# Layer 0 of all batches first, 512 columns wide, with its result parked in DRAM

## The edit

Layer 0 of all eight batches is done first, in four duos of two batches, so that one weight tile meets 512 columns. Its sums are split into high and low parts and stored to a DRAM scratch tensor `x1`; layer 1 loads them from there batch by batch. The down-projection of the next duo is issued matmul by matmul between the products of two layer-0 tiles. SBUF regions of layer 0 are used again by layers 1 to 3; the ring of raw weight tiles grows from 6 to 8 and the rings of split tiles from 2 to 4. The loop over batches is unrolled.

```diff
+DUOS = BATCHES // 2
+COLS = 2 * TOKENS
-TT = TOKENS // P
+TT = COLS // P
-RING = 6
+RAW_RING = 8
+RING = 4
+    x1 = nc.dram_tensor("x1", [BATCHES, P, 2, KT, TOKENS], F32, kind="Internal").ap()
...
+            def store_x1(n, i):
+                g = OT * n + i
+                sp.wait_ge(x1_lo_ready, g + 1)
+                for b in range(2):
+                    sp.dma_start(x1[2 * n + b, :, :, i, :],
+                                 x1_stage[:, g % 2, :, b * TOKENS:(b + 1) * TOKENS].bitcast(F32)).then_inc(x1_stored[g % 2], 16)
...
+            def load_in1(t):
...
+                sp.dma_start(in1[t % 2][:, :, :, :].rearrange("p h k c -> p (h k c)").bitcast(F32),
+                             x1[t].rearrange("p h k c -> p (h k c)")).then_inc(in1_landed[t % 2], 16)
...
+            def base0_high(n, i):
...
+                for k in range(KT):
+                    product(bank[i % 4], [(w0_hi[:, i, k, :], in0[n % 2][:, 0, k, :]),
+                                          (w0_hi[:, i, k, :], in0[n % 2][:, 1, k, :])], k == 0, False)
...
+            def base0_low(n, i):
...
+                product(bank[i % 4], [(w0_lo[:, i, k, :], in0[n % 2][:, 0, k, :]) for k in range(KT)], False, False)
...
+            def down_step(n, m):
+
+                k, s = m // TT, m % TT
...
+                product(bank[4 + s][:, 0:2 * HL],
+                        [(in0[n % 2][:, 0, k, tok], awr[:, k, :, :].rearrange("p a c -> p (a c)"))], k == 0, k == KT - 1)
+                product(bank[4 + s][:, 0:HL], [(in0[n % 2][:, 1, k, tok], awr[:, k, 0, :])],
+                        False, k == KT - 1, down_done if s == TT - 1 and k == KT - 1 else None)
...
+            def base0_beside_down(n, i, half):
...
+                m = 16 * half
+                for j in range(3 * KT):
+                    k, part = (j // 2, j % 2) if j < 2 * KT else (j - 2 * KT, 2)
+                    weights = w0_lo if part == 2 else w0_hi
+                    product(bank[i % 4], [(weights[:, i, k, :], in0[n % 2][:, 1 if part == 1 else 0, k, :])],
+                            j == 0, False)
+                    if j % 3 != 2:
+                        down_step(n + 1, m)
+                        m += 1
...
+            for n in range(DUOS):
+                for i in range(4 if n == 0 else 0, OT):
+                    if i in (4, 5) and n + 1 < DUOS:
+                        base0_beside_down(n, i, i - 4)
+                    else:
+                        base0(n, i)
+                    up0(n, i)
+                if n + 1 < DUOS:
+                    turn(n + 1)
+
+            for q, (layer, t, i) in enumerate(TILES):
+                if layer == 1:
+                    layer1(q, t, i)
+                else:
+                    layer2(q, t, i)
+                if q in AFTER_L2:
+                    layer3_rank(AFTER_L2[q])
+                if q - 1 in AFTER_L2:
+                    layer3_up(AFTER_L2[q - 1])
```

More of the change, by code:

```diff
@@ L70, with tile_order @@
 AX_X = mybir.AxisListType.X
[L73 to L78, removed]
-GATE_STEPS = 22
-WARM_UP = 24
+RAW_RING = 8
+RING = 4
+GATE_STEPS = 22
+def tile_order():
+    order = [(1, 0, i) for i in range(OT)]
+    for t in range(BATCHES):
+        if t + 1 < BATCHES:
+            order += [(1, t + 1, 0), (1, t + 1, 1), (1, t + 1, 2)]
+            for i in range(5):
+                order += [(2, t, i), (1, t + 1, i + 3)]
+            order += [(2, t, 5), (2, t, 6), (2, t, 7)]
+        else:
+            order += [(2, t, i) for i in range(OT)]
+    return order
@@ L83, in cond_resid_kernel, with l1_bank, l2_bank @@
+TILES = tile_order()
+PLACE = {tile: q for q, tile in enumerate(TILES)}
+L1_TILES_TO = [sum(x[0] == 1 for x in TILES[:q + 1]) for q in range(len(TILES))]
+AFTER_L2 = {PLACE[2, t, OT - 1] + 1: t for t in range(BATCHES - 1)}
+def l1_bank(t, i):
+    return 4 + (PAIRS * t + i // 2) % 3
+def l2_bank(t, i):
+    return ([4, 5, 0, 1] if t == BATCHES - 1 else [0, 1, 2, 3])[i // 2]
 def cond_resid_kernel(nc, x, lang_ids, coeff, ids, mask, w0, wr, a0, b0, w1, bias1, w2, a3, b3, out):
+    x1 = nc.dram_tensor("x1", [BATCHES, P, 2, KT, TOKENS], F32, kind="Internal").ap()
@@ L84, in cond_resid_kernel, with region, placed @@
     ctx = ExitStack()
     with ctx:
+        top = [1152]
+        def region(size):
+            at = top[0]
+            top[0] += size
+            return at
+        def placed(at, name, shape, dt):
+            return nc.alloc_sbuf_tensor_at(name, shape, dt, offset=at)
         def sb(name, shape, dt=F32):
-            return ctx.enter_context(nc.sbuf_tensor(name, shape, dt))
+            size = 4
+            for n in shape[1:]:
+                size *= n
+            return placed(region((size + 31) // 32 * 32), name, shape, dt)
@@ L102, in cond_resid_kernel @@
[L102 to L113, removed]
+        KB = 1024
@@ new lines, in cond_resid_kernel @@
+        at_w0_hi, at_w0_lo = region(32 * KB), region(32 * KB)
+        at_in0 = [region(32 * KB), region(32 * KB)]
+        at_raw_x = region(16 * KB)
+        at_lora = region(17 * KB)
+        at_in1 = region(16 * KB)
+        w0_hi = placed(at_w0_hi, "w0_hi", [P, OT, KT, P], F32R)
+        w0_lo = placed(at_w0_lo, "w0_lo", [P, OT, KT, P], F32R)
+        in0 = [placed(at_in0[s], f"in0_{s}", [P, 2, KT, COLS], F32R) for s in range(2)]
+        w0_raw = placed(at_in0[1], "w0_raw", [P, OT, KT, P], F32)
@@ L125, in cond_resid_kernel @@
         stat = sb("stat", [P, 8, TT])
+        w1_full = placed(at_w0_hi, "w1_full", [P, OT, KT, P], F32)
+        raw = placed(at_w0_lo, "raw", [P, RAW_RING, KT, P], F32)
+        hi_ring = placed(at_in0[0], "hi_ring", [P, RING, KT, P], F32R)
+        lo_ring = placed(at_in0[0] + 16 * KB, "lo_ring", [P, RING, KT, P], F32R)
+        in1 = [placed((at_in1, at_lora)[s], f"in1_{s}", [P, 2, KT, TOKENS], F32R) for s in range(2)]
+        in2 = [placed(at_in0[1] + s * 16 * KB, f"in2_{s}", [P, 2, KT, TOKENS], F32R) for s in range(2)]
+        in3 = placed(at_raw_x, "in3", [P, 2, KT, TOKENS], F32R)
         a3_raw = sb("a3_raw", [ROWS3, D])
@@ L154, in cond_resid_kernel @@
[L154 to L159, removed]
+        down_hi, down_lo = sums[:, 4:4 + TT, 0:HL], sums[:, 4:4 + TT, HL:2 * HL]
+        gatedT_ps = bank[4]
+        rank_ps = bank[7][0:ROWS3, 0:TOKENS]
+        x_landed = [sem(f"x_landed{c}") for c in range(QUARTERS)]
+        w0_landed = [sem(f"w0_landed{i}") for i in range(OT)]
@@ L192, in cond_resid_kernel @@
         block = ctx.enter_context(nc.Block())
[L194 to L208, removed]
+        flat = "p k c -> p (k c)"
@@ new lines, in load_flat @@
+            def load_flat(dst, src, landed):
+                sp.dma_start(dst, src).then_inc(landed, 16)
+            def store_x1(n, i):
[5 more added lines that the diff above has]
+            def load_in1(t):
+                if t < 2:
+                    for s in range(2):
+                        sp.wait_ge(x1_stored[s], 32 * OT // 2)
+                if t == 0:
+                    sp.wait_ge(awr_lo_ready, 1)
+                    sp.wait_ge(b0_lo_ready, 1)
+                elif t == 1:
+                    sp.wait_ge(l0_done, OT * DUOS)
+                else:
+                    sp.wait_ge(tile_done, PLACE[1, t - 2, OT - 1] + 1)
+                    for s in range(2):
+                        sp.wait_ge(x1_stored[s], 32 * OT // 2 * (t // 2 + 1))
+                sp.dma_start(in1[t % 2][:, :, :, :].rearrange("p h k c -> p (h k c)").bitcast(F32),
+                             x1[t].rearrange("p h k c -> p (h k c)")).then_inc(in1_landed[t % 2], 16)
@@ new lines, in load_tile @@
+            def load_tile(q, expert):
+                layer, t, i = TILES[q]
+                slot = q % RAW_RING
+                if q < RAW_RING:
+                    sp.wait_ge(l0_done, OT * (DUOS - 1) + q + 1)
+                    sp.dma_start(w1_full[:, q, :, :].rearrange(flat), w1[q]).then_inc(w1_landed[q], 16)
+                else:
+                    sp.wait_ge(lo_ready, q - RAW_RING + 1)
+                dst = raw[:, slot, :, :].rearrange(flat)
+                if layer == 1:
+                    sp.dma_start(dst.bitcast(I32), mask[t, i]).then_inc(raw_landed[slot], 16)
+                else:
+                    sp.dma_start(dst, w2[bass.ds(expert, 1), i, :, :].rearrange("e p c -> (e p) c")
+                                 ).then_inc(raw_landed[slot], 16)
@@ L255, in load_layer3 @@
                              ).then_inc(b3_landed, 16)
[L257 to L265, removed]
+            load_w0(0)
+            for c in range(QUARTERS):
+                load_x(0, c)
+            load_w0(1)
+            load_flat(a0_raw[:, :, :].rearrange(flat), a0, a0_landed)
             load_flat(wr_raw[:, :, :].rearrange("p k e -> p (k e)"), wr, wr_landed)
@@ L287, in _ @@
-            sp.wait_ge(ids_landed, 16)
-            load_layer3(0)
[L290 to L295, removed]
-                sp.wait_ge(a3_ready, t)
-                sp.wait_ge(b3_ready, t)
-                load_layer3(t)
```

(333 more changed lines are left out.)

665 lines of the change are left out of this document (153 added, 512 removed).

## The computation

```python
# x: (8, 256, 1024)
x = x + x @ W0.T + 2.0 * lora(x)       # layer 0: W0 shared by all batches; lora: 8 experts of rank 16,
                                       #   gated by the top 2 of (x @ Wr.T + language bias)
x = x + x @ W1.T + b + coeff[b] * (x @ (2 * mask[b] - 1))   # layer 1: a matrix per batch
x = x + x @ W2[adapter[b]].T                                # layer 2: a matrix per batch
x = x + (x @ B3[adapter[b]].T) @ A3[adapter[b]].T           # layer 3: rank 16 per batch
```

## Baseline

| what | value |
| --- | --- |
| time, median of 3 runs | 647.44 us (647.03 to 648.17) |
| span of the profiled execution | 646.2 us |
| matmuls on TensorE | 5288, busy 637.2 us (99%) |
| weight loads on TensorE | 5288, busy 635.4 us (98%) |
| VectorE, ScalarE busy | 400.0 us (62%), 331.6 us (51%) |
| moved by DMA | 97.37 MB, mean 151 GB/s |

### Profiler output for the unedited kernel

The page is one execution under the profiler, slowest core; times in us unless marked ns, Lnnn a source line. Parts: engine busy times, 40 slices in busy tenths (PEclk is TensorE's granted clock), DMA queues, the critical chain, the costliest instruction groups (busy, mean ns, idle before and its releaser), DMA issues.

```text
span 646.2 us, 13709 instructions
## 1 busy us (share of the span) xinstructions
PE 637.2 (99%) x5288; PEld 635.4 (98%) x5288; DVE 400.0 (62%) x668; ACT 331.6 (51%) x442; POOL 5.5 (1%) x15
## 2 busy tenths in 40 slices
PE   8999999999999999999999999999999999999996
PEld 7999999999999999999999999999999999999995
DVE  4879545775367752768427674386653875548772
ACT  4676325754167532774327734277343764337652
POOL 1100000000000000000000000000000000000000
PEclk9999999999999999999999999999999999999999
DMA  7976323563235523455214652337423473305811
GB/s 267 410 265 199 130 68 116 161 233 106 97 102 183 198 97 97 130 186 200 94 69 153 197 184 79 97 130 236 150 65 97 158 257 100 98 34 179 279 62 66
DMA packets 31225, 97.37 MB, mean 151 GB/s; under 512 B 4578, under 2 KB 5602, under 8 KB 31202
## 3 DMA queue, kind: packets, MB, share of 16 engines
q1 hardware_dynamic: 26882, 89.19, 41.0%
q10 hardware_dynamic: 4320, 7.87, 3.4%
HBM read 88.65 MB, written 8.39 MB: 150 GB/s over the span
## 4 chain that ended last, share of the span: by engine, by line
PE 97%; DMA 1%; ACT 0%; POOL 0%; SPq 0%; issue 0%; DVE 0%; ACTq 0%
PE sums L332 97%; DMA raw<-in_w 1%; PE sums L394 0%; POOL raw L325 0%; ACT stage L737 0%; ACT w_hi L567 0%; SPq L258 0%; DVE rank_rows L910 0%; ACT rank_rows L616 0%; SPq L227 0%; ACTq L739 0%
## 5 line engine op out<-in xcount | busy, mean ns | idle before, releaser
L332 PE MATMUL sums<-in_hi,hi_ring 128*128 128x256 f32 x1024 | 252.7, 284 | 0.0
L332 PE MATMUL sums<-in_lo,hi_ring 128*128 128x256 f32 x1024 | 251.8, 283 | 0.0
L785 DVE TENSOR_TENSOR lo_ring<-raw,hi_ring 128x1024 fp32r<-128x1024 f32 x128 | 156.6, 1223 | 99.8 <-ACT hi_ring L567 99.6
L567 ACT ACTIVATE hi_ring<-raw 128x1024 fp32r<-128x1024 f32 x128 | 135.4, 1057 | 140.0 <-PE sums L332 120.4
L332 PEld LDWEIGHTS sums<-in_lo,hi_ring 128*128 128x128 f32 x1024 | 196.5, 192 | 0.0
L332 PEld LDWEIGHTS sums<-in_hi,hi_ring 128*128 128x128 f32 x1024 | 196.4, 192 | 0.0
L332 PE MATMUL sums<-in_hi,lo_ring 128*128 128x256 f32 x1024 | 146.4, 283 | 0.0
L332 PEld LDWEIGHTS sums<-in_hi,lo_ring 128*128 128x128 f32 x1024 | 133.2, 192 | 0.1
L332 PE MATMUL sums<-in_hi,w_hi 128*128 128x256 f32 x512 | 125.3, 284 | 1.1 <-ACT w_hi L567 0.7
L332 PE MATMUL sums<-in_lo,w_hi 128*128 128x256 f32 x512 | 125.1, 283 | 0.2 <-DVE in_lo L986 0.2
L760 DVE TENSOR_TENSOR raw<-raw,w_full 128x1024 f32<-128x1024 f32 x64 | 78.2, 1222 | 36.1 <-ACT raw L545 35.9
(11 more groups left out here) (86 smaller groups left out, 431.4 us busy)
## 6 DMA issues: line engine op xcount, KB each, us to landing
raw<-in_w SPq DMA_DIRECT2D x72, 512.0 KB, 3.5
raw<-in_mask SPq DMA_DIRECT2D x64, 512.0 KB, 3.3
out<-stage ACTq DMA_DIRECT2D x30, 256.0 KB, 4.0
raw<-in_x SPq DMA_DIRECT2D x14, 512.0 KB, 3.3
w_full<-in_w SPq DMA_DIRECT2D x8, 512.0 KB, 9.4
a_raw<-in_a SPq DMA_DIRECT2D x48, 64.0 KB, 3.5
w_full<-in_x SPq DMA_DIRECT2D x2, 512.0 KB, 5.1
w_full<-in_a SPq DMA_DIRECT2D x1, 512.0 KB, 8.1
```

Source lines behind the costliest of these rows:

```text
L332: mm = pe.matmul(o, w, v, start=first and n == 0, stop=last and n == len(parts) - 1, skip_group_check=True)
L567: act.activation(dst, raw[:, slot_of(j), :, :], ACT.Copy).then_inc(hi_ready, 1)
L785: dve.tensor_tensor(lo.rearrange(flat), raw[:, slot_of(j), :, :].rearrange(flat), hi.bitcast(F32).rearrange(flat), ALU.subtract).then_inc( ...
```

## Measured

Faster: a run takes 1.2% less time than it did.

| | before | after |
| --- | --- | --- |
| time, median of four runs each | 647.78 us | 639.48 us |
| ratio, with its 95% interval | | 0.9877 [0.9863, 0.9891] |
| span of the profiled execution | 646.2 us | 638.6 us |
| matmuls | 5288 | 4424 |
| moved by DMA | 97.37 MB | 131.31 MB |

A forecast was written before the change was run, and what follows sets the result against it. The prediction took TensorE to bound the kernel, with 97% of the chain. It summed 647.4 - 21.6 (wider products) - 1 (start) + 2 (handovers) = 627 us, with a range of 621 to 635 us in 8 of 10 cases.

The forecast's parts named there:

- TensorE bounds the kernel: Whole kernel: TensorE holds 97% of the chain and layer-0 matmuls wait 1.1 us in all, so matmul spacing counts.
- A wide product takes 215 ns: Layer-0 products and LoRA up-products: 512 columns take 215 ns against 240 ns for two narrow ones, saving 21.6 us.
- a floor set by its weight load: Matmul spacing: a minimum of about 120 ns per matmul, most likely its weight load, which streaming 512 columns would hide.
- If every matmul pays the 13 ns, a wide one takes 226 ns and 12 us are saved: Layer-0 and LoRA up-products, alternative case: 13 ns above streaming paid by every matmul, 226 ns each, only 12 us saved.
- Interleaving the down-projection brings nothing: Down-projection between layer-0 products: no gain, each step still has two loads behind narrow products, 2 x 117 ns as before.
- 1 us gained at the start, 2 us lost at handovers: Kernel start: a wide first tile fills transfer waits better, about 1 us gained; new handovers cost 2 us.
- the gating of the first duo: First two batches side by side: one of three places of new handovers that together were put at 2 us lost.
- The up-product of layer 3 waits for its rank rows: Layer 3: one of three places of new handovers that together were put at 2 us lost.
- ScalarE and VectorE fall behind in layers 1 and 2: Streamed tiles without layer 0 between: 3 us a batch lost, 659 us with 226 ns products; chance of any slower end 0.07.

## Afterwards

### Why the prediction was wrong

The main cause of the 8.3 us is the width of the layer-0 products. With every product of 512 columns issued as two of 256, and all else of the change kept, the kernel took 649.31 us, 0.3% more than the kernel before in runs beside it. The changed kernel took 0.9877 of the time before, so the width is worth 1.55%, 10 us, and the rest of the change costs about 2 us. A duo is two batches side by side, 512 columns.

- **TensorE bounds the kernel.** Right. TensorE held 97% of the chain before and holds 92% after. Layers 1 to 3 kept their 256 columns and 120.0 ns: from 261.25 to 631.27 us they run as one piece of 3084 matmuls. The wait of layer-0 matmuls before was put at 1.1 us in all; that is one of three groups, and with the other two it is 1.3 us.
- **A wide product takes 215 ns.** This is the step that failed. It measured 226.7 ns, so 864 x 13.3 ns = 11.5 us were saved where 21.6 us had been put down; those 10 us are most of the miss of 12.5 us. The prediction took the 120 ns of a 256-column product for a floor set by its weight load, which a long product would hide. Spacings at three widths show a line instead: 120.0 ns at 256 columns, 226.7 ns at 512, and 173.8 ns with 575 of the layer-0 products cut to 384 columns, at a mean granted clock of 0.995 to 0.999 in these runs. Each 128 columns add about 53 ns, one cycle of 2.4 GHz per column, and 13 to 14 ns are left over at every width. The Trainium skill, page "TensorE: Matmul & The Clock Gate", section "Back-to-back issue gap", gives N / 2.4 + 2.5 ns for the isolated gap at full clock, which makes 215.8 ns for 512 columns, an estimate from that page. The stream of this kernel, with float32r operands and a new weight load for every matmul, does not agree with it, and the measured 226.7 ns decide.
- **If every matmul pays the 13 ns, a wide one takes 226 ns and 12 us are saved.** This second branch of the prediction is what happened. With it the sum gives 647.4 - 12 - 1 + 2 = 636 us, above the range that was stated. It was set aside because 32 down-projection matmuls of 272 and 136 columns start 117 ns apart on average, though they are narrower. That was evidence about narrow products only: by the line above, such a pair would take 197 ns, and it takes 234 ns. Something else holds a pair with a product as narrow as 136 columns, while layer-0 products of 256 columns or more show nothing of it. In the trace of the kernel before, the weight loads of such pairs start nearly evenly (at 14.60, 14.70, 14.83, 14.94 us), while the matmuls start 0.18 and 0.06 us apart in turn (14.65, 14.83, 14.89, 15.07 us). A pace set by the loads is a reading of these rows that no run tests.
- **Interleaving the down-projection brings nothing.** Nearly right: it costs. With the down-projections put in one piece behind a layer-0 tile, the kernel took 637.43 us, 2.1 us less by the ratios to the kernel before. A duo was 0.28 us shorter in the chain, and the wait of 1.58 us at the first interleaved step was gone but for 0.2 us.
- **1 us gained at the start, 2 us lost at handovers.** The gain did not come in the profiled execution: the second tile starts at 14.36 us instead of 11.50 us, and taking away the 24 products done by then (5.44 and 2.88 us) leaves 8.92 against 8.62 us. It is not the same in every execution. Three variants with the same wide first tile started their second tile at 13.63 us (64 weight columns in 575 products), 13.58 us (384 columns) and 13.20 us (down-projections in one piece), which leaves 8.19, 8.14 and 7.76 us. The loss at handovers was 1.58 us in duo 0 and 1.16 us before a late mask tile in layer 1, 2.7 us in all. That is near the 2 us in size, but partly by luck: TensorE did not wait for the gating of the first duo. The 1.58 us came because the first interleaved step needed the x of duo 1, whose split waits for a buffer. The wait at the mask tile was 0.3 to 0.9 us in the profiles of the four variants. The up-product of layer 3 waits for its rank rows (the outputs of the rank products before it) only in the last batch, 1.0 us, as before.
- **ScalarE and VectorE fall behind in layers 1 and 2.** This way to end slower did not come about: behind the late mask tile there is no wait of TensorE until the last rank rows.

The sum as measured in the two profiled executions: 11.5 us saved; about 0.8 us lost to interleaving, 1.6 us in duo 0, 1.2 us in layer 1's first batch and 0.3 us at the start, 3.9 us in all. That leaves 7.6 us, the difference of the two spans (646.2 and 638.6 us). The medians of the timed runs differ by 8.3 us; the profiled run after took 640.43 us, 0.95 us more than its median of 639.48 us.

Open is what the 13.3 ns are. With 64 instead of 128 weight columns in 575 products they did not shrink; the products stood 230 ns apart, and the kernel took 641.4 us, though each weight load became shorter, 134 instead of 188 ns. So they are not in proportion to the weight columns. In the kernel before, layer-3 products with 96 weight and 256 moving columns start 117.3 ns apart, 2.7 ns less than those with 128, and no run shows why these two differences have opposite signs.

### What to carry to other kernels

Where TensorE is the bound, plot the spacing of matmul starts against their moving columns before costing a change of width: two widths of the same kind of product give the part per matmul and the part per column, while a mix with much narrower products gives neither. Wider products then save the part per matmul times the matmuls that go away, here 13.3 ns each. Reordering work for the sake of width has its own price at the seams, and the waits to look for are buffers that two stages share.

### What was not expected of the hardware

Products with 64 weight columns and 512 moving columns stood 230 ns apart, 3 ns more than those with 128, although their weight loads took 134 instead of 188 ns. The down-projection steps between wide products were no cheaper than in one piece: 64 of its matmuls cost 0.28 us more in a duo, although each step followed a product that streams for over 200 ns.
